# Reordering the loads, the degree count and the layer change of a two-layer graph kernel

## The chip, the cores and the metric

The kernel runs on one core of one Trainium2 chip: TensorE (matmuls into PSUM), VectorE, ScalarE, GpSimd, SyncE, and 16 DMA engines that move data between HBM and SBUF. The metric is the device time of one execution in microseconds (us), lower being better; the measured value is the median of several runs.

## The reference

Two graph layers over 10,000 nodes with 512 features and 2,500 edges (sorted by destination), each edge of one of three relations. All arithmetic is fp32.

```python
h = relu(layernorm(x))                       # layer 0: a GIN layer with relations
out = h @ W_self + b_self
for r in range(3):
    agg = segment_sum(h[src] * (edge_type == r)[:, None], dst)
    out += relu((h + agg) @ W1[r] + b1[r]) @ W2[r] + b2[r]
x = x + out
h = relu(layernorm(x))                       # layer 1: a GCN layer with self loops
deg = 1 + segment_sum(1, dst);  norm = deg**-0.5
agg = segment_sum((h @ W_gcn)[src] * norm[src] * norm[dst], dst)   # loops included
x = x + (agg + b_gcn) @ W_dense + b_dense
```

## The kernel before

**Blocks.** Nodes go in 20 blocks of 500 (`BN`), four columns of 125 partitions (`J`, `P`). Layer 0 writes its result to `mid` in HBM, layer 1 reads it from there.

**fp32 in three passes.** Every matrix product splits both sides into a high part (a rounded copy, made by ScalarE: `high_part` for a weight, L378) and a low part (what is left, subtracted by VectorE: `low_part`, L373), and does three matmuls (`split_product`, L265). The weights are loaded and split once, ahead of and during block 0 (the `head`), in the list `weights`: W_self, W1[0], W2[0], W1[1], W2[1], W1[2], W2[2], numbered 0 to 6.

**The slot table.** At the start VectorE, ScalarE and TensorE turn the edge list into a table: for each block and relation up to 64 slots, each with a source node and a place in the block. `hot` is a 0/1 mask of each edge's block and relation, `before` its running count, `rank` the edge's place in its group, `pick` the 0/1 mask of the place; `slots_of` multiplies `pick` with `pairs` (source and place) into the table. Only when the table is there can GpSimd gather rows of x with an indirect DMA (`gather`, L568): one gather a block and relation, into the one buffer `rows.x`, so the next one waits until VectorE and ScalarE have normalised and split the last (`rows.ready`).

**Layer 0, one block.** `own` multiplies the block by W_self. For each relation TensorE adds the gathered rows by a 0/1 selection (`aggregate`, in halves), VectorE and ScalarE sum and split it (`summed`), and 4 steps of `first` (W1), `hidden` (ScalarE: relu and high part, VectorE: low part) and `second` (W2) follow, 12 steps a block. A `first` or a `second` is 12 matmuls. The order of each engine's work is written out by hand (`body` of each engine, `early`, `body` and `last` of TensorE). While the last 4 steps of a block run, the next block's rows are normalised (`own` of VectorE), transposed (`transpose`) and aggregated.

**The head.** In block 0 each engine's `body` also makes the remaining high and low parts, and the degrees: VectorE builds the masks `hot_q` (bucket) and `hot_p` (row), TensorE multiplies them (`degrees`), and waits for VectorE's copy (`deg_ready`). The SyncE queue issues all loads and stores in the order of its code, and stands still at each of its waits; it stores the transposed W_gcn (`gcn_t`) to HBM for later. GpSimd zeroes four columns of `res` once that store has landed (L554), and SyncE loads the first residual block behind this.

**From layer 0 to layer 1.** The last block has its own TensorE order (`last`): all four last `first` steps, then the product of step 7, then the four last `second` steps output column by output column. Then the two weights of layer 1 are fused into one (W_gcn times W_dense), from `gt_whole` and `dense_whole`, which SyncE loads at L496 and L497. VectorE's `evacuate_late` takes the output columns and makes the low parts of the fusion operands between them. When the last block's rows are in `mid`, GpSimd gathers for blocks 0 and 1 of layer 1 (`gather1`) and adds the bias to the residual (`add_bias`). In layer 1 TensorE alternates between `aggregate1` (transposes and gathered rows, summed in PSUM) of the next block and `multiply` of this one; ScalarE's `own1` rescales a block's rows, `split1` splits gathered rows, `summed1` the sums.

## Time and profile before

| | |
|---|---|
| median of 3 runs | 2054.42 us (2052.61 to 2054.71) |
| the profiled execution | 2055.61 us, of which its span is 2054.1 us |
| TensorE busy | 1996.4 us, 97% of the span |
| VectorE, ScalarE, GpSimd busy | 1198.6, 881.7, 354.3 us |
| mean granted TensorE clock | 0.987 of full |
| DMA | 136.57 MB, 66 GB/s over the span |

The rows shown further down are of this one execution. Engines are PE (TensorE matmuls), DVE (VectorE), ACT (ScalarE), POOL (GpSimd) and SP (SyncE); times are us from the start of the span. An L number is the line in the kernel; many operations share a helper's line. An idle time in square brackets is that of the engine just before the instruction, with the instruction that ended it. The granted clock is 1.00 at 2.4 GHz and 0.50 at 1.2 GHz; over a stretch with both it lies between.

### The profile page before, as it was taken

How to read it: one execution, taken by the hardware profiler on the slowest of the kernel's cores; microseconds unless marked ns; L12 is line 12 of the kernel's file. 1: busy time of each engine (PE TensorE's matmuls, PEld its weight loads, DVE VectorE, ACT ScalarE, POOL GpSimd, SP SyncE). 2: the span in 40 equal slices, each digit the busy share in tenths (PEclk: the TensorE clock that was granted, in tenths of full speed). 3: DMA queues.
4: the chain of work that ended last, by engine and by line, in shares of the span. 5: the costliest groups of instructions: out<-in, count | busy, mean ns of one | idle time of the engine just before them, and what ended most of it. 6: DMA issues, size and time to landing. Idle time of an engine off the chain costs nothing.

```text
span 2054.1 us, 27758 instructions
## 1 busy us (share of the span) xinstructions
PE 1996.4 (97%) x8960; PEld 1615.8 (79%) x8960; DVE 1198.6 (58%) x2472; ACT 881.7 (43%) x1485; POOL 354.3 (17%) x386
## 2 busy tenths in 40 slices
PE   5899999999999999999999999999999995999999
PEld 3688888888888888888888888888888884888887
DVE  5675555555555555556555555565555535778885
ACT  3444353453443534534434345344343434565553
POOL 1011101011011010110110101101101005556552
PEclk8899999999999999999999999999999997999999
DMA  8002202102022022020120220202202106365553
GB/s 268 7 16 60 67 6 66 51 21 66 15 56 67 6 68 57 15 66 19 50 68 7 67 60 12 67 22 47 68 8 67 47 19 153 111 173 168 162 166 119
DMA packets 47136, 136.57 MB, mean 66 GB/s; under 512 B 8742, under 2 KB 8758, under 8 KB 39447
## 3 DMA queue, kind: packets, MB, share of 16 engines
q1 hardware_dynamic: 37436, 115.35, 20.1%
q0 software_dynamic: 9600, 20.59, 3.6%
q8 instruction: 17, 0.28, 0.1%
q14 instruction: 41, 0.34, 0.1%
q10 hardware_dynamic: 42, 0.02, 0.0%
HBM read 104.76 MB, written 42.17 MB: 72 GB/s over the span
## 4 chain that ended last, share of the span: by engine, by line
PE 93%; issue 3%; DMA 2%; DVE 1%; ACT 1%; POOL 0%; SPq 0%; POOLq 0%; ACTq 0%; DVEq 0%
PE out_bank L268 18%; PE out_bank L269 18%; PE out_bank L270 18%; PE hid_bank L268 11%; PE hid_bank L270 10%; PE hid_bank L269 10%; PE sum_bank L1110 3%; PE sum_bank L1101 2%; PE hid_bank L1242 1%; PE sum_bank L1242 1%; PE sum_bank L1235 1%; PE hid_bank L1235 1%; DMA dense_whole<-in_L_gnn_W_dense 1%; DMA res<-mid 0%; DMA rows_x<-in_x,index 0%
## 5 line engine op out<-in xcount | busy, mean ns | idle before, releaser
L268 PE MATMUL hid_bank<-g_hi,w_hi 128*128 128x500 f32 x960 | 377.7, 393 | 0.0
L268 PE MATMUL out_bank<-w_hi,hid_hi 128*125 128x512 f32 x944 | 374.2, 396 | 3.0 <-DVE deg L892 3.0
L270 PE MATMUL hid_bank<-g_hi,w_lo 128*128 128x500 f32 x960 | 374.8, 390 | 0.0
L269 PE MATMUL out_bank<-w_lo,hid_hi 128*125 128x512 f32 x944 | 374.1, 396 | 0.0
L269 PE MATMUL hid_bank<-g_lo,w_hi 128*128 128x500 f32 x960 | 373.8, 389 | 0.0
L270 PE MATMUL out_bank<-w_hi,hid_lo 128*125 128x512 f32 x944 | 372.1, 394 | 0.0
L843 DVE TENSOR_TENSOR hid_lo<-hid_bank,hid_hi 128x500 fp32r<-128x500 f32 x236 | 160.1, 678 | 351.8 <-ACT hid_hi L679 351.8
L669 ACT ACTIVATE g_hi<-sum_bank 128x500 fp32r<-128x500 f32 x240 | 140.6, 589 | 318.4 <-DVE sum_bank L832 318.4
L268 PE MATMUL out_bank<-ws_hi,g_hi 128*125 128x512 f32 x640 | 254.1, 397 | 6.9 <-DVE g_lo L946 5.4
L675 ACT ACTIVATE hid_bank<-hid_bank,b_col 128x500 f32<-128x500 f32 x240 | 155.6, 649 | 242.7 <-PE hid_bank L270 242.7
L270 PE MATMUL out_bank<-ws_hi,g_lo 128*125 128x512 f32 x640 | 253.8, 397 | 0.0
L269 PE MATMUL out_bank<-ws_lo,g_hi 128*125 128x512 f32 x640 | 252.7, 395 | 0.0
L832 DVE TENSOR_TENSOR sum_bank<-sum_bank,ht 128x500 f32<-128x500 f32 x240 | 152.6, 681 | 140.3 <-PE sum_bank L1110 140.3
L574 POOL COPY index<-slots_sb 128x1 int32 (+1 forms) x60 | 11.0, 183 | 1263.1 <-DVE rows_xr L177 1262.1
L268 PEld LDWEIGHTS hid_bank<-g_hi,w_hi 128*128 128x128 f32 x960 | 180.9, 188 | 44.1 <-issue 7.7
L268 PEld LDWEIGHTS out_bank<-w_hi,hid_hi 128*125 128x125 f32 x944 | 175.3, 186 | 46.7 <-DVE deg L892 3.2
L270 PEld LDWEIGHTS out_bank<-w_hi,hid_lo 128*125 128x125 f32 x944 | 175.5, 186 | 45.6
L270 PEld LDWEIGHTS hid_bank<-g_hi,w_lo 128*128 128x128 f32 x960 | 180.4, 188 | 36.8
L269 PEld LDWEIGHTS hid_bank<-g_lo,w_hi 128*128 128x128 f32 x960 | 180.5, 188 | 36.5
L269 PEld LDWEIGHTS out_bank<-w_lo,hid_hi 128*125 128x125 f32 x944 | 175.2, 186 | 43.1
L835 DVE TENSOR_TENSOR g_lo<-sum_bank,g_hi 128x500 fp32r<-128x500 f32 x240 | 151.8, 674 | 8.6 <-ACT g_hi L669 0.2
L679 ACT ACTIVATE hid_hi<-hid_bank 128x500 fp32r<-128x500 f32 x236 | 138.8, 588 | 25.1
(196 smaller groups left out, 2423.8 us busy)
## 6 DMA issues: line engine op xcount, KB each, us to landing
res<-mid SPq DMA_DIRECT2D x20, 903.0 KB
h<-in_x SPq DMA_DIRECT2D x20, 896.0 KB
res<-in_x SPq DMA_DIRECT2D x20, 896.0 KB
mid<-res SPq DMA_DIRECT2D x19, 903.0 KB
out<-res SPq DMA_DIRECT2D x19, 896.0 KB
w_whole<-in_L_gnn_W SPq DMA_DIRECT2D x6, 1024.0 KB, 14.7
res<-mid SPq DMA_DIRECT2D x20, 104.8 KB
h<-in_x SPq DMA_DIRECT2D x20, 104.0 KB
```

Source lines behind the costliest of these rows:

```text
L268: pe.matmul(bank, s_hi, m_hi, start=start, stop=False)
L269: pe.matmul(bank, s_hi, m_lo, start=False, stop=False)
L270: return pe.matmul(bank, s_lo, m_hi, start=False, stop=stop)
L669: act.activation(g_hi[r][:, c, :], sum_bank[c % 2][:, 0:BN], ACT.Copy).then_inc(g_high, 1)
L675: act.activation(z, z, ACT.Relu, bias=b1_col[:, s:s + 1]).then_inc(z_relued, 1)
L679: act.activation(late_hi[s % KC] if late else hid_hi[s % 2][:, :], z, ACT.Copy).then_inc(z_high, 1)
L832: dve.tensor_tensor(bank, bank, ht[:, c, :], ALU.add).then_inc(agg_added, 1)
L835: dve.tensor_tensor(g_lo[r][:, c, :], sum_bank[c % 2][:, 0:BN], g_hi[r][:, c, :].bitcast(F32), ALU.subtract).then_inc(g_ready, 1)
L843: dve.tensor_tensor(lo, hid_bank[s % 2][:, 0:BN], hi.bitcast(F32), ALU.subtract)\
L1101: mm = pe.transpose(sum_bank[c % 2][:, j * P:(j + 1) * P], h[:, j, c * 128:(c + 1) * 128], ident[0:P, 0:P])
L1110: mm = pe.matmul(sum_bank[c % 2][:, 0:BN], rows.xr[:, c * 128:(c + 1) * 128], rows.select[:, :], start=True, stop=True)
L1235: mm = pe.matmul(u_bank[c][:, j * P:(j + 1) * P], h[:, j, c * 128:(c + 1) * 128], ident[0:P, 0:P], start=(j == 0), stop=False, is_transpos ...
```

## The change

Loads and gathers. SyncE issues the load of W_gcn behind that of W_self, and stops ahead of the load of W1[2] until the first two gathers have landed; the store of the transposed W_gcn and the first residual load come behind that. GpSimd's wait for that store moves behind the first two gathers. The transposes of W_gcn go to other PSUM banks, and two of the four behind the slot matmuls. The masks of the table change their layout, with the edges innermost. In block 0 the second gather's statistics come ahead of hidden step 0, and the weights' parts 3, 4 and 6 move within `body`.

Degrees. `hot_p` and `hot_q` move into the buffer of relation 0's input, free after step 3; they are built behind hidden steps 4 and 7, the degree matmuls come behind W1 step 8 and TensorE's wait for them behind the next product. GpSimd copies the degree column behind the next gather.

Layer change. The fusion operands are loaded ahead of the wait for step 7's W2 product. In `last` that product comes behind W1 step 8, not 11. ScalarE and VectorE take the fusion operands first, ahead of block 0's rescaling and of the first output column. In layer 1 block 1's residual is loaded earlier, its rescaling comes behind the first sums, and the first bias add waits for the sums' low parts.

```diff
-            pairs = sb("pairs", [P, EJ, 2, W], F32, at)
-            hot = sb("hot", [P, EJ, W], BF16, at)
-            hot_q = sb("hot_q", [P, EJ, NB * J], BF16, at)
+            pairs = sb("pairs", [P, 2, W, EJ], F32, at)
+            hot = sb("hot", [P, W, EJ], BF16, at)
...
-            hot_p = sb("hot_p", [P, EJ, P], BF16, at)
...
+                ranks = sb("ranks", [P, W, EJ], F32, at)
+            with ExitStack() as at:
+                hot_p, hot_q = sb("hot_p", [P, EJ, P], BF16, at), sb("hot_q", [P, EJ, NB * J], BF16, at)
             g0 = half("g_hi0"), half("g_lo0")
...
-            p_fuse, p_deg = hid_bank, sum_bank[0]
+            p_bias, p_fuse, p_deg = hid_bank, out_bank[2:], sum_bank[0]
...
@@ SyncE
-                    sp.dma_start(gcn[:, :, :], w_gcn.rearrange("(k p) n -> p k n", p=128)).then_inc(gcn_in, 16)
                     for i, (w, whole, _, _) in enumerate(weights):
+                        if i == 1:
+                            sp.dma_start(gcn[:, :, :], w_gcn.rearrange("(k p) n -> p k n", p=128)).then_inc(gcn_in, 16)
+                        if i == 5:
+                            sp.wait_ge(rows.gathered, 32)
                         sp.dma_start(whole, w.rearrange("(k p) n -> p k n", p=128)).then_inc(w_in[i], 16)
...
                     sp.wait_ge(g_ready, KC * R * NB)
+                    sp.dma_start(gt_whole[:, :, :].rearrange("p k n -> p (k n)"), gcn_t_dram).then_inc(fuse_in, 16)
+                    sp.dma_start(dense_whole[:, :, :], w_dense.rearrange("(k p) n -> p k n", p=128)).then_inc(fuse_in, 16)
                     sp.wait_ge(c_done, J * (STEPS * NB - KC + 2))
                     load1(0, 0)
-                    sp.dma_start(gt_whole[:, :, :].rearrange("p k n -> p (k n)"), gcn_t_dram).then_inc(fuse_in, 16)
-                    sp.dma_start(dense_whole[:, :, :], w_dense.rearrange("(k p) n -> p k n", p=128)).then_inc(fuse_in, 16)
...
+                    load1(1, 1)
                     sp.wait_ge(rows1[R - 1].gathered, 16)
                     sp.wait_ge(fused_up, KC)
-                    for i in range(1, RES):
+                    for i in range(2, RES):
                         load1(i, i)
@@ GpSimd
-                    pool.wait_ge(gt_stored, 16)
-                    pool.memset(res[:, :, D:XW], 0.0).then_inc(cleared, 1)
                     pool.wait_ge(rounds_ready, 1)
...
-                        pool.wait_ge(dinv_ready, 1)
                         pool.tensor_tensor(res[:, :, 0:D], res[:, :, 0:D],
                                            bias[0:P, :].unsqueeze(1).to_broadcast([P, J, D]), ALU.add)
+
+                    def degrees(b):
+                        pool.wait_ge(dinv_ready, 1)
                         pool.tensor_copy(res[:, :, DINV], dinv[:, bass.ds(J * b, J)]).then_inc(biased, 1)

                     gather(0, True)
                     gather(1)
+                    pool.wait_ge(gt_stored, 16)
+                    pool.memset(res[:, :, D:XW], 0.0).then_inc(cleared, 1)
                     with pool.Fori(0, NB - 1) as b:
                         gather(R * b + 2)
                         residual(b)
                         gather(R * b + 3)
+                        degrees(b)
                         gather(R * b + 4)
...
                     pool.wait_ge(biases_copied, 2)
+                    pool.wait_ge(u_ready, KC)
                     add_bias(0, 0)
@@ ScalarE
                         hidden(b, 1)
+                        if head:
+                            act.wait_ge(tables_done, 1)
+                            high_part(act, 3)
...
                         hidden(b, 6)
+                        if more_blocks:
+                            nodes.root_on_scalar(act, b + 1)
                         if head:
                             high_part(act, 6)
-                        if more_blocks:
-                            nodes.root_on_scalar(act, b + 1)
...
-                            own1(0, 0, 0)
                             act.wait_ge(fuse_in, 32)
                             act.activation(gt_hi[:, :, :], gt_whole[:, :, :], ACT.Copy).then_inc(fuse_high, 1)
                             act.activation(dense_hi[:, :, :], dense_whole[:, :, :], ACT.Copy).then_inc(fuse_high, 1)
+                            own1(0, 0, 0)
...
-                    high_part(act, 0)
-                    nodes.relu_on_scalar(act, 0, h)
-                    for k in range(KC):
+                    def gcn_transposed(k):
                         act.wait_ge(gt_up, k + 1)
                         act.activation(gcn_t[:, k, :], p_fuse[k % 2][:, :], ACT.Copy).then_inc(gt_copied, 1)
+                    nodes.root_on_scalar(act, 0)
+                    nodes.relu_on_scalar(act, 0, h)
+                    act.wait_ge(biases_up, 2)
+                    act.activation(bias2[:, :], p_bias[1][:, :], ACT.Copy).then_inc(biases_copied, 1)
+                    high_part(act, 0)
                     transposed(0, 0, None, u_bank)
+                    transposed(0, 1, None, u_bank)
+                    gcn_transposed(0)
+                    gcn_transposed(1)
                     high_part(act, 1)
-                    transposed(0, 1, None, u_bank)
+                    gcn_transposed(2)
+                    gcn_transposed(3)
                     high_part(act, 2)
...
                     act.wait_ge(t_done1, KC)
+                    summed1(0, 0)
                     own1(1, 0, 1)
-                    summed1(0, 0)
@@ VectorE
-                            if j == 1:
+                            if j == 0:
                                 dve.wait_ge(fuse_high, 1)
...
-                            if j == 2:
+                            if j == 1:
                                 dve.wait_ge(fuse_high, 2)
...
                         hidden(b, 1)
-                        if head:
-                            low_part(dve, 3)
                         summed(R * b + 1, 1, 0)
                         hidden(b, 2)
                         if head:
-                            one_hot(hot_q, iota_q, NB * J, qidx)
+                            low_part(dve, 3)
...
-                            dve.wait_ge(deg_up, 1)
-                            dve.tensor_scalar(deg[:, :], p_deg[0:P, 0:NB * J], 1.0, None, ALU.add).then_inc(deg_ready, 1)
+                            low_part(dve, 4)
                         hidden(b, 4)
                         if head:
-                            low_part(dve, 4)
+                            dve.wait_ge(z_done, KC)
+                            one_hot(hot_q, iota_q, NB * J, qidx)
...
                         hidden(b, 7)
                         if head:
-                            low_part(dve, 6)
+                            one_hot(hot_p, iota_p, P, prt).then_inc(hots_ready, 1)
                         if more_blocks:
                             stats(R * (b + 1))
                         hidden(b, 8, not more_blocks)
+                        if head:
+                            dve.wait_ge(deg_up, 1)
+                            dve.tensor_scalar(deg[:, :], p_deg[0:P, 0:NB * J], 1.0, None, ALU.add).then_inc(deg_ready, 1)
+                            low_part(dve, 6)
+                            degrees_on_vector()
...
-                    link(dve.tensor_tensor(pick[:, :, 0, 0:W], before[:, :, :].rearrange("p w i -> p i w"), hot[:, :, :], ALU.mult))
-                    link(dve.tensor_reduce(rank[:, :], pick[:, :, 0, 0:W], AX.X, ALU.add))
+                    link(dve.tensor_tensor(ranks[:, :, :], before[:, :, :], hot[:, :, :], ALU.mult))
+                    link(dve.tensor_reduce(rank[:, :], ranks[:, :, :].rearrange("p w i -> p i w"), AX.X, ALU.add))
...
                     low_part(dve, 2)
+                    stats(1)
                     hidden(0, 0)
-                    stats(1)
                     rows.split_on_vector(dve, 1)
@@ TensorE
                         first(b, 4, head)
-                        if head:
-                            degrees()
                         second(b, 3)
...
                         first(b, 8, head)
+                        if head:
+                            degrees()
                         second(b, 7)
+                        if head:
+                            pe.wait_ge(deg_ready, 1)
                         transpose(b + 1, 0)
...
                         early(b)
-                        for s in range(STEPS - KC, STEPS):
+                        first(b, STEPS - KC)
+                        second(b, STEPS - KC - 1)
+                        for s in range(STEPS - KC + 1, STEPS):
                             first(b, s)
-                        second(b, STEPS - KC - 1)
                         pe.wait_ge(hid_ready, STEPS * (b + 1) + 2)
...
-                                           pairs[:, i, :, :].rearrange("p a w -> p (a w)"),
+                                           pairs[:, :, :, i].rearrange("p a w -> p (a w)"),
...
-                        mm = pe.matmul(p_rank[0:P, 0:W], tri_16[:, :], hot[:, i, :], start=(i == 0), stop=(i == EJ - 1))
+                        mm = pe.matmul(p_rank[0:P, :], tri_16[:, :], hot[:, :, i], start=(i == 0), stop=(i == EJ - 1))
...
                     slots_of(0)
+                    transpose_gcn(2)
+                    transpose_gcn(3)
```

## Rows read from the trace of the kernel before

**Rows 1.** Waits of TensorE, whole run: who for whom: us, times, longest.

```profile
PE sum_bank L1110 <- DVE rows_xr L177: 15.2, 2, 13.8
...
PE sum_bank L1110 <- DVE g_lo L835: 1.6, 1, 1.6
```

**Rows 2.** Timeline of TensorE in the head: start, duration, instruction, idle before it.

```profile
28.58 4.63 PE L1271 MATMUL out_bank<-pairs,pick 125*128 125x120 f32 x40
...
54.27 1.20 PE L1110 MATMUL sum_bank<-rows_select,rows_xr 128*128 128x500 f32 x2 [13.76 <-DVE rows_xr L177]
...
63.18 0.46 PE L268 MATMUL hid_bank<-g_hi,w_hi 128*128 128x500 f32 x1
...
94.02 0.79 PE L268 MATMUL out_bank<-w_hi,hid_hi 128*125 128x512 f32 x1 [3.05 <-DVE deg L892]
...
122.67 1.02 PE L1101 MATMUL sum_bank<-ident,h 125*128 125x125 f32 x8
```

**Rows 3.** Stretches: busy us (instructions) of each engine, granted clock, DMA share, GB/s.

```profile
10.00:26.00 16.00, 11.39 (x33) 5.86 (x32) 15.57 (x26) 7.94 (x12) 0.00 (x0) 0.86 1.05 387
94.02:100.12 6.10, 6.10 (x14) 4.77 (x15) 2.88 (x2) 3.83 (x5) 0.00 (x0) 0.50 0.00 0
1540.00:1643.00 103.00, 103.00 (x457) 83.34 (x456) 56.33 (x142) 38.58 (x68) 11.19 (x11) 1.00 0.21 57
```

**Rows 4.** Timeline of VectorE in the head.

```profile
16.11 2.56 DVE L1034 TENSOR_TENSOR pick<-before,hot 125x1200 f32<-125x1200 f32 x1
18.70 1.40 DVE L1035 TENSOR_REDUCE rank<-pick 125x20 f32<-125x1200 f32 x1
...
23.02 3.03 DVE L985 TENSOR_TENSOR pick<-iota_s,rank 125x640 f32<-125x640 f32 x4
...
26.86 2.28 DVE L376 TENSOR_TENSOR ws_lo<-ws_whole,ws_hi 128x2048 fp32r<-128x2048 f32 x1
33.24 0.22 DVE L992 TENSOR_SCALAR empty<-out_bank 128x60 f32<-128x60 f32 x1 [4.10 <-PE out_bank L1271]
...
49.23 0.69 DVE L163 BATCH_NORM_STATS2 rows_small<-rows_x 128x6 f32<-128x512 f32 x1 [10.70 <-DMA rows_x<-in_x,index]
...
86.03 2.76 DVE L978 TENSOR_TENSOR hot_p<-iota_p,prt 125x2500 bf16<-125x2500 f32 x1
```

**Rows 5.** Timeline of GpSimd in the head.

```profile
37.10 0.11 POOL L554 MEMSET res<- 125x16 f32 x1 [31.51 <-DMA gcn_t_dram<-gcn_t]
...
39.54 1.19 POOL L577 DMA_INDIRECT rows_x<-in_x,index  x1 [0.97 <-POOL index L574]
```

**Rows 6.** Landing of the gathers of the first 140 us.

```profile
DMA to landing us min/median/max: 3.2/3.3/9.6
```

**Rows 7.** Groups by line: busy us, mean ns, idle before.

```profile
L843 DVE TENSOR_TENSOR hid_lo<-hid_bank,hid_hi 128x500 fp32r<-128x500 f32 x236 | 160.1, 678 | 351.8 <-ACT hid_hi L679 351.8
...
L675 ACT ACTIVATE hid_bank<-hid_bank,b_col 128x500 f32<-128x500 f32 x240 | 155.6, 649 | 242.7 <-PE hid_bank L270 242.7
```

**Rows 8.** Timeline of TensorE at the layer change.

```profile
1710.98 0.79 PE L268 MATMUL sum_bank<-dense_hi,gt_hi 128*128 128x512 f32 x1 [9.76 <-DVE dense_lo L855]
...
1742.16 0.78 PE L268 MATMUL out_bank<-ws_hi,g_hi 128*125 128x512 f32 x1 [5.40 <-DVE g_lo L946]
```

**Rows 9.** Timeline of ScalarE at the layer change.

```profile
1704.99 1.89 ACT L730 ACTIVATE dense_hi<-dense_whole 128x2048 fp32r<-128x2048 f32 x1
...
1736.17 2.93 ACT L742 ACTIVATE h<-res 125x512 f32<-125x512 f32 x4 [7.52 <-DMA res<-mid]
```

**Rows 10.** Timeline of VectorE at the layer change.

```profile
1708.65 2.27 DVE L855 TENSOR_TENSOR dense_lo<-dense_whole,dense_hi 128x2048 fp32r<-128x2048 f32 x1
...
1727.31 5.70 DVE L177 TENSOR_TENSOR rows_xr<-rows_y,rows_xr 64x512 fp32r<-64x512 f32 x1 [0.17 <-ACT rows_xr L195]
```

**Rows 11.** Timeline of SyncE at the layer change.

```profile
1715.86 1.70 SPq L506 DMA_DIRECT2D mid<-res  x2
```

**Rows 12.** Timeline of GpSimd at the layer change.

```profile
1719.46 1.05 POOL L611 DMA_INDIRECT rows_x<-mid,index  x1 [12.01 <-issue]
```

More of the change, by code:

```diff
@@ L600, in _ @@
                     residual(NB - 1)
+                    degrees(NB - 1)
                     def gather1(b, place):
@@ L693, in body @@
                         if head:
-                            act.wait_ge(deg_ready, 1)
-                            act.activation(root[:, :], deg[:, :], ACT.Sqrt).then_inc(root_ready, 1)
                             high_part(act, 5)
                             act.wait_ge(gt_stored, 16)
-                            act.wait_ge(biases_up, 2)
                         summed(R * b + 2, 2, 0, (z_done, STEPS * b + 1))
@@ L712, in body @@
                         hidden(b, 8, not more_blocks)
+                        if head:
+                            act.wait_ge(deg_ready, 1)
+                            act.activation(root[:, :], deg[:, :], ACT.Sqrt).then_inc(root_ready, 1)
                         if more_blocks:
@@ L772, in _ @@
                     act.wait_ge(hot_ready, 1)
-                    act.activation(before[:, :, :], hot[:, :, :].rearrange("p i w -> p w i"), ACT.Copy)\
-                        .then_inc(hot_copied, 1)
+                    act.activation(before[:, :, :], hot[:, :, :], ACT.Copy).then_inc(hot_copied, 1)
                     act.wait_ge(cols_up, 1)
@@ L797, in _ @@
                     more.on_scalar(act, rounds, 0, sum_bank, g_hi[0])
+                    rows.stats_on_scalar(act, 1)
                     hidden(0, 0)
-                    rows.on_scalar(act, 1)
-                    act.wait_ge(tables_done, 1)
-                    high_part(act, 3)
+                    rows.split_on_scalar(act, 1)
                     body(0, True, True)
@@ L902, in body @@
                         hidden(b, 6)
-                        if head:
-                            degrees_on_vector()
                         if more_blocks:
@@ L1026, in _ @@
                     dve.wait_ge(counts_up, 1)
-                    link(dve.tensor_tensor(before[:, :, 0], before[:, :, 0], p_rank[0:P, 0:W], ALU.add))
+                    link(dve.tensor_tensor(before[:, :, 0], before[:, :, 0], p_rank[0:P, :], ALU.add))
                     sums = before[:, :, :].rearrange("p w i -> p (w i)")
@@ L1170, in early @@
                         first(b, 4, head)
-                        if head:
-                            degrees()
                         second(b, 3)
@@ L1195, in body @@
                         first(b, 8, head)
+                        if head:
+                            degrees()
                         second(b, 7)
+                        if head:
+                            pe.wait_ge(deg_ready, 1)
                         transpose(b + 1, 0)
@@ L1285, in _ @@
                     pe.wait_ge(consts, 2)
[L1286 removed]
+                    pe.matmul(p_bias[0][:, :], ones[0:R + 1, :], bias_rows[:, :], start=True, stop=True).then_inc(biases_up, 1)
                     pe.wait_ge(dense_in, 16)
@@ L1289, in _, with transpose_gcn @@
                     for k in range(KC):
-                        pe.matmul(p_fuse[1][:, :], bg_col[:, k:k + 1].to_broadcast([128, 128]), dense[:, k, :],
+                        pe.matmul(p_bias[1][:, :], bg_col[:, k:k + 1].to_broadcast([128, 128]), dense[:, k, :],
                                   start=(k == 0), stop=False)
-                    pe.matmul(p_fuse[1][:, :], ones[0:1, :], bias2[0:1, :], start=False, stop=True).then_inc(biases_up, 1)
+                    pe.matmul(p_bias[1][:, :], ones[0:1, :], bias2[0:1, :], start=False, stop=True).then_inc(biases_up, 1)
+                    def transpose_gcn(k):
+                        if k >= 2:
+                            pe.wait_ge(gt_copied, k - 1)
+                        for m in range(KC):
+                            mm = pe.transpose(p_fuse[k % 2][:, m * 128:(m + 1) * 128], gcn[:, m, k * 128:(k + 1) * 128],
+                                              ident[:, :])
+                        mm.then_inc(gt_up, 1)
                     pe.wait_ge(scanned, 1)
@@ L1296, in _ @@
                     pe.wait_ge(gcn_in, 16)
-                    for k in range(KC):
-                        if k >= 2:
-                            pe.wait_ge(gt_copied, k - 1)
-                        else:
-                            pe.wait_ge(biases_copied, k + 1)
-                        for m in range(KC):
-                            mm = pe.transpose(p_fuse[k % 2][:, m * 128:(m + 1) * 128], gcn[:, m, k * 128:(k + 1) * 128],
-                                              ident[:, :])
-                        mm.then_inc(gt_up, 1)
+                    transpose_gcn(0)
+                    transpose_gcn(1)
                     pe.wait_ge(nodes.ready, J)
```

25 lines of the change are left out of this document (11 added, 14 removed).

## The prediction

> **What bounds it.** I read the waits of TensorE over the whole run first. All of over 1 us lie in the first 95 us and between 1701 and 1742 us; the longest is the first aggregation's, for the gathered rows [rows 1]. In the steady stretch TensorE is busy without a gap, 457 matmuls in 103 us, 0.225 us each, so a product of 12 takes about 2.75 us [rows 3]. The change can therefore act at two places only: the head (to the transposes of block 1, at 122.67 [rows 2]) and the passage from layer 0 to layer 1 (to the first output product, at 1742.16 [rows 8]). What lies behind a place moves with it.
>
> Next came TensorE's timeline in the head [rows 2]: the reader is to see 13.76 us of waiting ahead of 54.27. VectorE's [rows 4] shows what was late: it stood 10.70 us for the first gather's data. GpSimd's [rows 5] says why: its memset, queued ahead of that gather, waited 31.51 us for the store of the transposed W_gcn, so the gather was issued only at 39.54. The landings [rows 6] end it: 9.6 us at most, against 3.3 in the middle, with the residual and block-1 loads, which the same memset released, in flight beside it.
>
> **The head, up to the first aggregation.** The gather now needs only the slot table (ready at S; 33.97 before, 33.24 plus three small operations, 0.73 [rows 4]). On VectorE the rank product read at a stride of 80 bytes and took 2.56 for 1200 values; the reduction behind it read in order, 1.40 [rows 4]. Now the product reads in order and the reduction at that stride. No row has a strided reduction: at best 1.40, by the nearest strided row 2.56. I take 2.56; product and reduction swap prices and the masks still start at 23.02. The lower bound starts them 1.2 earlier. The Trainium skill (SBUF — State Buffer, section "Door 1: The DMA port swizzle") says that an access pays when it leaves its 16-byte line, so that 4 fp32 values is as far as one strides for free; the 2.56 agrees. By that rule the masks start when they did; without it, 1.2 earlier.
>
> The low part of W_self then ends at 29.14 (26.86 + 2.28 [rows 4]). What changes is TensorE: its 40 slot passes, 4.63 us from 28.58 [rows 2], no longer queue behind all transposes of W_gcn, which waited for ScalarE. They start with the first quarter of the masks at 23.8 and end at 28.4 at full clock, 33.1 at half; from 10 to 26 the granted clock was 0.86 on average, so part of that was at the lower level [rows 3]. I take 29.8, nearer the fast row, hence S = 30.5; bounds 28.7 and 33.8. The gather: index copy and issue 1.4 (the row from memset to issue has 2.4 [rows 5]), landing 3.3, since the four weights ahead have landed by 28 (1.05 MB at 387 GB/s is 2.7 us [rows 3]) and SyncE holds back the other two and all behind them. Then 5.0 of normalising (49.23 to 54.27 [rows 2, 4]). The rows are ready at 40.4, not 54.2.
>
> From there to the first W1 product it took 8.91 us (54.27 to 63.18 [rows 2]) for 28 matmuls that need 6.3 at full rate; with a shorter wait ahead I take 7.8 (bounds 6.7 and 8.9): 48.2 instead of 63.18, **15.0 gained**.
>
> **The rest of the head.** From 63.18 to 122.67 are 59.5 us, of which 9.0 were lost: 1.4 for the second gather's rows and 1.6 behind a late low part [rows 1], 3.05 for the degrees, and 2.9 behind it, because 14 matmuls from 94.02 ran at a granted clock of 0.50, the 1.2 GHz level, and took 6.10 instead of 3.16 [rows 2, 3]. So the work is 50.5. The first two waits go: the second gather lands at 44.8 and its statistics come ahead of hidden 0; the low part of W1[1] goes behind hidden 2. The degree masks move behind hidden 4 and hidden 7, and there I expect a new wait. The second gather releases two weights and the store on SyncE (8.1 us of transfer, about 2 to complete: 55.7); behind the store stand GpSimd's memset and the third gather, which meets 2 MB of loads again, so 9.6: it lands at 66.9. From there VectorE and ScalarE hand the work to and fro: statistics to the root 1.7, hidden 3 1.3, splitting 1.4, high part 1.9, low part 2.3, hidden 4 0.7, bucket masks 1.8 (2.76 scaled by 1600/2500 values [rows 4]), half a sum 2.7, hidden 5 1.3, low part 2.3, half a sum 2.7, hidden 6 1.1, block 1's variance 3.1, root 0.2, high part 1.9, hidden 7 2.0, row masks 2.8. (A hidden step is two copies of 0.65 and a subtraction of 0.68 [rows 7], less what overlaps; splitting is two copies; half a sum is four operations of 0.68; a high part is the 1.89 of its shape [rows 9]; statistics are 0.69 per 512 values [rows 4].) That is 31.2, so the masks are done at 98.1. TensorE is there after 16 products, four aggregations of 0.45 and some 0.9 of small waits: 48.2 + 44.0 + 1.8 + 0.9 = 94.9. It waits 3.2, much as it did for the degrees, and I charge the same 2.9 of low clock. Lost now: 0.9 + 3.2 + 2.9 = 7.0, against 9.0: **2.0 gained**. Head 17.0: block 1's transposes at 105.7.
>
> Moved at no cost: the loads of W1[2] and W2[2] (wanted 25 us after they land), the store, the residual and block-1 loads (used after 85), all queued on SyncE behind its new wait; the gcn load, one transfer later, covered by the bias products (2.7 without them); VectorE's wait for relation 0's products, long past when it is reached; the degree column, on GpSimd behind the next gather, which no longer waits for it.
>
> **The passage.** TensorE ended layer 0 at 1701.2 (1710.98 less 9.76 [rows 8]). Its 48 late products took 11.2, so they began at 1690.0. The product that covered hidden 11 now comes earlier; hidden 11 stands bare: 2 x 0.65 + 0.68 [rows 7] + hand-overs = **2.2 lost**. The late products end at 1703.4. The fusion operands are issued after step 7's product, six products before 1690.0: 1673.5; 5.4 of transfer and 2 to complete give 1681. ScalarE is free at 1691.3, its two copies of 1.89 [rows 9] end at 1695.1; VectorE: low part, one evacuation with statistics (1.4), low part of 2.27 [rows 10], done at 1699.2. So the wait of 9.76 goes and the fusion starts 7.6 earlier. The evacuations now end behind the last product, not behind dense_lo: from 1710.92 the chain to SyncE's small store took 4.94 with two evacuations [rows 10, 11]; with one it is 3.6: 1707.0, not 1715.86, and layer 1's gathers start at 1710.6, not 1719.46 [rows 12]. Fusion ends at 1714.6, its last high copy at 1715.2. Three tiles on ScalarE at 1.4 end at 1719.4; subtraction and aggregation 1.6; the sums' copies and subtractions 3.0: the first output product at 1724.0, or 1724.5 as the block-1 load, now issued ahead of the gathers, slows them a little. Two things stood there before: a row subtraction of 5.70 instead of 0.69, held while GpSimd added the bias [rows 10], which now waits for the sums (behind it on GpSimd stand gathers wanted 9 us later); and block 1's rescaling, 7.52 behind its load [rows 9], ahead of the sums on ScalarE. **17.6 gained.** The bias add now meets block 1's tiles and may cost 1.5; the first output product ran slow by about as much.
>
> Sum: 17.0 + 17.6 = 34.6. The profiled execution took 2055.6, its span 2054.1, the median of the runs 2054.4; against the median that is **2019.8**.
>
> **Rivals.** (a) VectorE keeps up and the masks are ready: no degree wait, no slow stretch, 6.1 less: 2013.7. For it: a chain of 17 steps can easily be 3 us shorter. Against: two high parts stand ahead of hidden steps in it. (b) GpSimd's residual add runs from about 63; VectorE starts a low part near 62. If the add comes first, the low part is held as the row subtraction was, 5.0 more [rows 10], some of it slack: the chain is 4.6 later, 2024.4. The Trainium skill (GPSIMD Engine Reference, section "Specifications") names this contention: with VectorE instructions that take two SBUF inputs. A low part is one; the held row agrees. (c) The passage's new gap of 2.2 brings the low clock (2.9) and the gathers land 2 later: 2024.7. (d) The change doesn't do what it says: the 9.6 belongs to the first gather itself, not to the loads beside it: 6.3 later, 2026.1. Against: the median is 3.3. (e) Slower: the slot passes now stream their columns at the 80-byte stride. A pass took 0.116 (4.63 / 40). Each further 0.1 us puts S 4 us later; the whole gain is gone at 1 us a pass, 9 times the row; at 10 times it is 2062. VectorE's strided row cost 1.8 times, which would give 2023.5.
>
> **Chances.** Forecast 0.52, (a) 0.17, (b) 0.12, (c) 0.10, (d) 0.05, (e) with a loss 0.02, a larger gain 0.02. The forecast's own spread is 2016 to 2023.5. Reaching past (a), (c) and (d), with S's bounds inside, gives 2011 to 2027. Within 0.2% (4 us, about what a measurement of this kernel can tell from no change) 0.02, slower 0.02, faster 0.96.
>
> **What would show it.** The first gather landing 3.3 after an issue near 32; the first aggregation near 40; a wait of about 3 ahead of the degree matmuls; none for dense_lo, but 2.2 ahead of the late products; in layer 1 the first output product 34 earlier than 1742. The forecast is wrong if the slot table comes after 34, or if TensorE waits for the masks not at all or for over 6.

## The result and the profile after

The changed kernel takes 2028.5 us (median of 4 runs, 2027.0 to 2029.5) against 2053.6 for the kernel before on the same chip: a ratio of 0.9875, 95% interval 0.9859 to 0.9891. It is faster, by 25 us where 34.6 were forecast, and its time lies 1.5 above the upper end of the range, 2027. The profiled executions have spans of 2026.9 and 2054.1; these 27.2 us can be followed in the traces.

TensorE's timeline in the changed kernel, head and layer change (start, duration, instruction, idle before it; line numbers are the changed kernel's):

```profile
24.16 10.37 PE L1290 MATMUL out_bank<-pairs,pick 125*128 125x120 f32 x40 [1.52 <-DVE pick L1001]
...
45.34 1.20 PE L1127 MATMUL sum_bank<-rows_select,rows_xr 128*128 128x500 f32 x2 [3.48 <-DVE rows_xr L175]
...
53.51 0.46 PE L266 MATMUL hid_bank<-g_hi,w_hi 128*128 128x500 f32 x1
...
103.14 2.33 PE L1202 MATMUL sum_bank<-hot_q,hot_p 125*125 125x80 bf16 x20 [1.99 <-DVE hot_p L994]
...
110.31 1.02 PE L1118 MATMUL sum_bank<-ident,h 125*128 125x125 f32 x8
...
1679.68 0.49 PE L266 MATMUL out_bank<-w_hi,g_hi 128*125 128x512 f32 x1 [2.07 <-DVE g_lo L860]
...
1692.50 0.39 PE L266 MATMUL sum_bank<-dense_hi,gt_hi 128*128 128x512 f32 x1
...
1707.81 1.20 PE L1261 MATMUL sum_bank<-rows_select,rows_xr 128*128 128x500 f32 x2 [2.10 <-DVE rows_xr L175]
...
1714.79 0.78 PE L266 MATMUL out_bank<-ws_hi,g_hi 128*125 128x512 f32 x1 [2.60 <-DVE g_lo L962]
```

Against [rows 2] the first aggregation comes 8.9 earlier, the first W1 product 9.7, block 1's transposes 12.4. Against [rows 8] the fusion starts 18.5 earlier, without a wait, and the first output product 27.4. Block 1's 12.4 are in that, so the layer change gave 15.0. Forecast were 17.0 in the head and 17.6 at the layer change; measured are 12.4 and 15.0, less 0.2 lost behind them.

The first row holds the surprise. The 40 slot passes took 4.63 [rows 2] and now take 10.37. They begin early, as meant (24.16, not 28.58), and end late (34.53, not 33.21). VectorE's timeline shows what that does to the slot table:

```profile
16.36 1.40 DVE L1051 TENSOR_TENSOR ranks<-before,hot 125x1200 f32<-125x1200 f32 x1
17.80 2.56 DVE L1052 TENSOR_REDUCE rank<-ranks 125x20 f32<-125x1200 f32 x1
...
23.27 3.03 DVE L1001 TENSOR_TENSOR pick<-iota_s,rank 125x640 f32<-125x640 f32 x4
...
34.56 0.22 DVE L1008 TENSOR_SCALAR empty<-out_bank 128x60 f32<-128x60 f32 x1 [5.18 <-PE out_bank L1290]
...
40.29 0.69 DVE L161 BATCH_NORM_STATS2 rows_small<-rows_x 128x6 f32<-128x512 f32 x1 [0.44 <-DMA rows_x<-in_x,index]
```

Compare with [rows 4]: product and reduction have swapped their prices and the masks start within 0.25 of where they did. The table is done at 35.29, 1.3 later than before and 4.8 later than forecast. The gather is issued at 36.89, not 39.54 [rows 5], and its data end VectorE's wait 3.4 later, where it landed 9.6 after its issue before [rows 6]. So the 8.9 gained up to the first aggregation came from the issue and the landing alone, while the table itself lost; the other 3.4 of the head come behind the first aggregation.

The stretches of the changed kernel say when TensorE's clock was low (each row: the stretch, its length, TensorE's busy us and instructions, granted clock, DMA share, GB/s):

```profile
24.00:34.50 10.50, 10.35 (x42) 1.00 0.29 106
...
106.00:111.00 5.00, 5.00 (x19) 0.60 0.02 5
1679.00:1684.00 5.00, 4.32 (x12) 0.66 0.01 2
...
1708.00:1712.00 4.00, 4.00 (x12) 0.64 0.94 244
1714.00:1718.00 4.00, 3.21 (x8) 0.57 0.78 214
```

The slow slot passes ran at the full granted clock, the 2.4 GHz level: the clock does not explain them. Behind the waits of 1.99 for the degree masks, of 2.07 for hidden 11 and of 2.1 and 2.6 in layer 1, part of the work ran at the 1.2 GHz level (0.60, 0.66, 0.64 and 0.57 on average over these stretches).

### The profile page after: what moved, and what is told of

It is laid out like the page before. It is cut to its first block, busy times and chain, and to the rows that moved or that the text cites. A ratio compares the mean times of both kernels' runs of the same rounds, so it can differ in the third digit from the quotient of the medians.

```text
span 2026.9 us, 27756 instructions
## 1 busy us (share of the span) xinstructions
PE 2000.3 (99%) x8960; PEld 1617.5 (80%) x8960; DVE 1194.4 (59%) x2472; ACT 880.5 (43%) x1485; POOL 357.7 (18%) x386
## 4 chain that ended last, share of the span: by engine, by line
PE 95%; DVE 2%; ACT 1%; DMA 1%; issue 0%; SPq 0%; POOL 0%; POOLq 0%; DVEq 0%; ACTq 0%
PE out_bank L266 18%; PE out_bank L267 18%; PE out_bank L268 18%; PE hid_bank L266 11%; PE hid_bank L268 11%; PE hid_bank L267 10%; PE sum_bank L1127 3%; PE sum_bank L1118 2%; PE sum_bank L1261 1%; PE hid_bank L1261 1%; PE sum_bank L1254 1%; PE hid_bank L1254 1%; PE out_bank L1290 1%; DMA h<-in_x 0%; DVE w_lo L374 0%
```

## The experiments

Each kernel's ratio is to the kernel before, measured on the same chip. The changed kernel itself was not measured again, so differences of a few us between two changed kernels are read from the traces.

**Edges outermost again.** Only the layout of masks and pairs goes back.

```diff
-pairs = sb("pairs", [P, 2, W, EJ], F32, at)
-hot = sb("hot", [P, W, EJ], BF16, at)
+pairs = sb("pairs", [P, EJ, 2, W], F32, at)
+hot = sb("hot", [P, EJ, W], BF16, at)
...
-           pairs[:, :, :, i].rearrange("p a w -> p (a w)"),
+           pairs[:, i, :, :].rearrange("p a w -> p (a w)"),
```

> The changed kernel with the masks and pairs of the slot table laid out as before (edges outermost, so TensorE streams the pairs in order); everything else as changed. Theory (the 80-byte stride of the streamed pairs is what the slot passes pay for): a pass costs 0.116 us again instead of 0.26, the passes end about 1.2 after the last quarter of the masks, the slot table is there at 29.5 to 30.5 instead of 35.29, the first aggregation at about 40 instead of 45.34, block 1's transposes about 5 earlier than 110.31, and the time is about 2023.5. Rival A (the passes are slow because they run while VectorE writes the masks beside them): passes stay at 0.26 and the time at 2028.5. Rival B (something behind the slot table sets the start as well, such as the W_self products or the landing): the table is 5 earlier but the time gains less than 2.

Measured: 2021.6, ratio 0.985 (0.9836 to 0.9863). TensorE's timeline:

```profile
23.94 6.35 PE L1289 MATMUL out_bank<-pairs,pick 125*128 125x120 f32 x40 [2.77 <-DVE pick L1001]
...
41.10 0.72 PE L1126 MATMUL sum_bank<-rows_select,rows_xr 128*128 128x500 f32 x2 [3.50 <-DVE rows_xr L175]
...
104.72 1.02 PE L1117 MATMUL sum_bank<-ident,h 125*128 125x125 f32 x8
...
1674.10 0.49 PE L266 MATMUL out_bank<-w_hi,g_hi 128*125 128x512 f32 x1 [2.07 <-DVE g_lo L860]
...
1685.45 0.39 PE L266 MATMUL sum_bank<-dense_hi,gt_hi 128*128 128x512 f32 x1
```

The masks were being written beside the passes here too, so rival A falls. The table is done at 31.06, a little later than expected, because this time the clock was low for part of the passes (0.50 from 26 to 28). The first aggregation comes 4.2 earlier than in the changed kernel; so much is shown to belong to the passes. Block 1's transposes come 5.6 earlier, the other 1.4 being a shorter low clock behind the degrees. They come 17.95 earlier than before, where the prediction said 17.0: with the passes it assumed, its head holds.

The time fell by 6.9, 2 more than expected. The layer change, which this edit does not touch, gave the rest: behind the same wait of 2.07 the late products took 11.35 here and 12.8 in the changed kernel, where the clock was low.

**The layout alone**, in the kernel before (the same edit the other way).

> The kernel before with only the masks and pairs of the slot table laid out edges innermost, as the change has them. There the slot passes start only when all masks are written. Theory (stride): 40 passes take about 10.4 instead of 4.63, the slot table comes at about 39.8 instead of 33.97, which is just past the 39.54 at which the first gather was issued, so the gather is some 2 later: 2055 to 2058. Rival A (masks being written beside the passes): passes stay at 4.6, time 2053.6 within 2.

Measured: 2053.8, ratio 0.9997 (0.9988 to 1.0006). The passes took 10.31 with all masks long written, so the price is the layout's own. The time, though, did not move, against the expectation (2055 to 2058); the passes kept to the theory and the time to the rival's figure. The gather was issued 3.0 later, at 42.56, but landed 7.8 after its issue instead of 9.6; the loads beside it were issued from 37.2 on in both kernels, so they were further on. The first aggregation came 1.2 later (55.51). By block 1's transposes 0.9 of that had gone, with less low clock behind the degrees, and the wait for dense_lo was 8.9 instead of 9.76. In the kernel before the slow passes are mostly hidden; the change uncovered them by taking away what the gather waited for.

**The stride by itself.** The pairs of two, four or ten edges stand side by side, so the streamed values are 8, 16 or 40 bytes apart.

```diff
-pairs = sb("pairs", [P, 2, W, EJ], F32, at)
+pairs = sb("pairs", [P, EJ // G, 2, W, G], F32, at)
...
-           pairs[:, :, :, i].rearrange("p a w -> p (a w)"),
+           pairs[:, i // G, :, :, i % G].rearrange("p a w -> p (a w)"),
```

> The changed kernel with the pairs of two edges side by side: TensorE streams them at a stride of 8 bytes; VectorE writes them in 20 operations of 120 values, so the masks start later and only the cost of a slot pass counts. Theory (one fetch brings 16 bytes, so that two values of one fetch are enough for the full rate): 0.116 to 0.13, as in order. Rival (any gap between values costs the same): 0.22 to 0.26, as at 16 and 80 bytes. The Trainium skill (SBUF: State Buffer, on its 16-byte lines) says that two accesses to a line are enough for the full rate, which is the first.

> The changed kernel with the pairs of four edges side by side, so that TensorE streams them at a stride of 16 bytes (80 in the changed kernel, 4 in the kernel before); VectorE writes them in 10 operations of 240 values instead of 2 of 1200, so the masks start later. Only the cost of a slot pass counts. Theory (each value is fetched by itself once the stride is 16 bytes or more): 0.26 as at 80 bytes. Rival (the cost grows with the distance): clearly under 0.2.

> The changed kernel with the pairs of ten edges side by side: TensorE streams them at a stride of 40 bytes; VectorE writes them in 4 operations of 600 values. At 16 bytes a pass took 0.222 and at 80 bytes 0.26. Theory (beyond one fetch a value the distance matters little): 0.22 to 0.26, whatever the granted clock is meanwhile. Rival (the cost follows the distance): under 0.2.

Measured, one run each: 2028.5, 2026.5 and 2029.3; VectorE's longer writing is in these times. What counts is the duration of one pass in ns (min/median/max, then first and last start). In order, in the kernel before:

```profile
L1271 PE MATMUL out_bank<-pairs,pick x40: 271/275/275, 28.6 to 32.9; 125*128 125x120 f32 x40
```

At 8 bytes:

```profile
L1292 PE MATMUL out_bank<-pairs,pick x40: 270/274/568, 27.2 to 33.2; 125*128 125x120 f32 x40
```

At 16 bytes:

```profile
L1292 PE MATMUL out_bank<-pairs,pick x40: 391/395/567, 25.7 to 34.2; 125*128 125x120 f32 x40
```

At 40 bytes:

```profile
L1292 PE MATMUL out_bank<-pairs,pick x40: 392/392/461, 24.5 to 32.9; 125*128 125x120 f32 x40
```

At 80 bytes, in the changed kernel:

```profile
L1290 PE MATMUL out_bank<-pairs,pick x40: 439/439/490, 24.2 to 34.1; 125*128 125x120 f32 x40
```

The reader is to see steps, not a slope: 8 bytes cost nothing, 16 and 40 cost the same 120 ns more, 80 another 45. What makes 80 dearer than 40 is not shown. So at 8 and at 40 bytes the theory was right; at 16 neither the theory (0.26, as at 80) nor the rival (under 0.2).

A duration is not the spacing, as passes overlap. From first to last start, divided by 39, the spacing is 0.110 us in order, 0.218 at 16 bytes, 0.215 at 40 and 0.254 at 80; 40 times the difference between 80 bytes and in order is about the 5.74 by which 10.37 exceeds 4.63. In the 8-byte kernel the clock was low for the first passes (0.50 from 28 to 30), so its spacing is not compared; its 40 passes took 6.21, against 6.35 in order in the edges-outermost kernel, which had a low clock for part of them too. VectorE's 20 operations for the pairs, instead of 2, made its masks 3.1 later, and the table still came earlier than at 80 bytes (its first operation at 33.49 instead of 34.56).

What the strided pass costs does not change with the clock. Stretches as above, the passes in order (edges outermost at the lower clock, then the combined kernel further down at the full one):

```profile
26.00:28.00 2.00, 2.00 (x11) 0.50 0.47 169
...
26.00:28.00 2.00, 2.00 (x21) 1.00 0.58 209
```

At 16 bytes, at the lower and at the full clock:

```profile
26.00:28.00 2.00, 2.00 (x11) 0.50 0.52 183
...
32.00:34.00 2.00, 2.00 (x11) 1.00 0.00 0
```

At 0.50 the stride of 16 bytes costs nothing on top; at 1.00 it takes away what the clock gives.

The change made a second stream of TensorE stride, that of the 20 rank matmuls (60 bf16 columns, now 40 bytes apart). There it cost next to nothing, 2.38 us instead of 2.30, so a stride is to be priced for its own matmul.

**Step 7's product last.**

```diff
-first(b, STEPS - KC)
-second(b, STEPS - KC - 1)
-for s in range(STEPS - KC + 1, STEPS):
+for s in range(STEPS - KC, STEPS):
     first(b, s)
+second(b, STEPS - KC - 1)
```

> The changed kernel with step 7's W2 product back behind W1 step 11 in the last block, all else as changed. Theory (that place bares hidden step 11, a wait of 2.07, and the granted clock at half behind it costs about 1.6): both go, the fusion starts about 3.7 earlier, 2025 against 2028.5. Rival (block 0's residual load, which waits for that product, comes 8 later and is late for ScalarE's rescaling, or the fusion then waits for its operands): the wait moves and the gain is under 1.5, or a loss.

Measured: 2024.5, ratio 0.9859 (0.9844 to 0.9874). TensorE's timeline:

```profile
108.72 1.02 PE L1118 MATMUL sum_bank<-ident,h 125*128 125x125 f32 x8
...
1686.93 0.39 PE L266 MATMUL sum_bank<-dense_hi,gt_hi 128*128 128x512 f32 x1
...
1703.47 1.20 PE L1260 MATMUL sum_bank<-rows_select,rows_xr 128*128 128x500 f32 x2 [3.33 <-DVE rows_xr L175]
...
1710.87 0.49 PE L266 MATMUL out_bank<-ws_hi,g_hi 128*125 128x512 f32 x1 [2.04 <-DVE g_lo L962]
```

Counted from block 1's transposes, the fusion starts 4.0 earlier than in the changed kernel (1578.2 against 1582.2 behind them), 0.3 more than expected: wait and low clock are gone, and the clock is 1.00 from 1674 to 1686. The low clock does not follow that wait each time: three kernels with the changed order here (edges outermost, and further down no hold and layer 1's order undone) had the same wait of 2.07, then late products of 11.3 and a start of the fusion at 1580.7. So the place of the product costs 2.5, and the other 1.5 is the clock. At the first output product 2.3 are left. The wait moved, as the rival had it, but to the gathered rows (3.33 instead of 2.10), not to the residual. The rest of the span's 3.9 is the head, 1.6 earlier by the clock behind the degrees alone.

**Degree matmuls behind step 7's product.**

```diff
-degrees()
 second(b, 7)
+degrees()
 pe.wait_ge(deg_ready, 1)
```

> The changed kernel with the degree matmuls behind the product of step 7 instead of ahead of it, so that they no longer wait for the row masks but their copy by VectorE is bare. Theory (the 1.99 wait ahead of the degree matmuls and the half clock behind it, about 3.5, are lost at that place): the wait goes, the bare copy costs about 1, block 1's transposes come 2.5 to 4.5 earlier than 110.31: 2024 to 2026. Rival (any gap there, of the copy too, brings the half clock): within 1.5 of 2028.5.

Measured: 2027.0, ratio 0.9864 (0.9849 to 0.9879). TensorE's timeline:

```profile
105.11 1.30 PE L1202 MATMUL sum_bank<-hot_q,hot_p 125*125 125x80 bf16 x20
...
108.15 1.07 PE L1118 MATMUL sum_bank<-ident,h 125*128 125x125 f32 x8 [1.74 <-DVE deg L926]
```

The wait for the masks went and one of 1.74 for VectorE's copy came, where 1 was expected. The time does not decide between theory (2024 to 2026) and rival (within 1.5 of 2028.5). From the first W1 product to block 1's transposes are 53.3 instead of 56.8, 3.5 less; but kernels with the change's own order here took from 53.8 to 57.2 in these runs, as the clock fell or held. The gain is between 0.5 and 4, and up to the first W1 product this kernel was 1.35 behind the changed one.

**No hold on SyncE.** The wait for the first two gathers ahead of the load of W1[2] is left out.

```diff
-if i == 5:
-    sp.wait_ge(rows.gathered, 32)
```

> The changed kernel without SyncE's wait for the first two gathers, so that the loads of W1[2] and W2[2] follow the others at once and the store of the transposed W_gcn comes some 25 us earlier. Theory (the first gather's landing of 9.6 in the kernel before came from the loads in flight beside it): the two loads end near 32.5, ahead of the gather's issue at 36.9; only the store (1.05 MB, 2.7 us) meets it, so it lands 4 to 6 after its issue instead of 3.3 and the head starts 1 to 2.5 later; later on the memset waits less than 13.7. Time 2028 to 2031. Rival (the landing does not depend on what is in flight): 3.3 again, and 2028.5 within 1.

Measured: 2026.4, ratio 0.9868 (0.9852 to 0.9883). The first gather, with the 1 MB store beside it, lands 4.3 after its issue (3.3 in the changed kernel, 9.6 with 2 MB of loads beside it [rows 6]):

```profile
DMA to landing us min/median/max: 4.3/4.3/4.3
```

So the landing belongs to what is in flight beside the gather; rival (d) of the prediction falls. The first W1 product comes 0.6 later than in the changed kernel, and a wait of 0.8 further on in the head does not occur. The time missed the expectation (2028 to 2031), on the fast side; 1.5 of that is the clock behind the wait for hidden 11, as said above. No gain from the hold is to be seen.

**Head only.** The whole layer change is undone.

> The changed kernel with the whole layer change undone (place of step 7's product, loads of the fusion operands and of block 1's residual, order of ScalarE's and VectorE's work there, wait of the bias add); the head and the degrees stay changed. Theory (two places that add up: of the 27.2 us by which the span got shorter, 12.4 come from the head and 14.8 from the layer change): 2041 to 2042.5, with the 9.8 wait for dense_lo and the row subtractions of over 5 us back. Rival (the passage's gain hangs on the head's, or the head's on chance in the clock): over 2 away from 2041.5.

Measured: 2042.1, ratio 0.9944 (0.993 to 0.9957). The two places add up. TensorE's waits (who for whom: us, times, longest) show the one for dense_lo of [rows 8] again, and a long one for the third tile's rows, behind the held subtraction of [rows 10]:

```profile
PE sum_bank L266 <- DVE dense_lo L870: 9.3, 1, 9.3
...
PE sum_bank L1258 <- DVE rows_xr L175: 6.1, 1, 6.1
```

**Layer 1's order undone**, the rest of the layer change kept.

```diff
-load1(1, 1)
 sp.wait_ge(rows1[R - 1].gathered, 16)
 sp.wait_ge(fused_up, KC)
-for i in range(2, RES):
+for i in range(1, RES):
...
-pool.wait_ge(u_ready, KC)
 add_bias(0, 0)
...
-summed1(0, 0)
 own1(1, 0, 1)
+summed1(0, 0)
```

> The changed kernel with three parts of the layer change undone: the first bias add no longer waits for the sums' low parts, block 1's rescaling stands ahead of the first sums again, and its residual load comes behind the gathers; the place of step 7's product and the early fusion operands stay. Theory (the held row subtraction of the kernel before is one of two terms of the layer change): the fusion still starts 82.2 us behind the first late... that is, as early as in the changed kernel, but a row subtraction takes over 5 again and the first output product comes 4 to 6 later: 2032 to 2034.5. Rival (with the fusion early, GpSimd's add meets other work and the order is worth nothing): 2028.5 within 1.5.

Measured: 2033.0, ratio 0.9901 (0.9886 to 0.9917). (The 82.2 in the expectation is a slip, and nothing follows from it.) VectorE's third row subtraction is held again while GpSimd adds the bias, as in [rows 10]:

```profile
1705.88 5.68 DVE L175 TENSOR_TENSOR rows_xr<-rows_y,rows_xr 64x512 fp32r<-64x512 f32 x1 [0.17 <-ACT rows_xr L193]
```

TensorE's timeline:

```profile
1689.96 0.39 PE L266 MATMUL sum_bank<-dense_hi,gt_hi 128*128 128x512 f32 x1
...
1717.84 0.79 PE L266 MATMUL out_bank<-ws_hi,g_hi 128*125 128x512 f32 x1 [4.19 <-DVE g_lo L960]
```

From the start of the fusion to the first output product are 27.9 instead of 22.3. So of the passage's 15.0 some 5.6 come from these three parts together.

**Combined.** Edges outermost, step 7's product last, degree matmuls later; the same edits.

> The changed kernel with three things together: pairs and masks with the edges outermost, step 7's product last, the degree matmuls behind step 7's product. Theory (the three losses are at three places and add): block 1's transposes at 102 to 103.5, the fusion starts without a bare hidden step, 2017 to 2019. Rival (they share a cover, such as the clock or VectorE's chain, and what one gives the next takes): 2020 or more, no better than the edges-outermost kernel alone at 2021.6.

Measured: 2018.25, ratio 0.9827 (0.9813 to 0.984), clear of the changed kernel's interval. TensorE's timeline:

```profile
24.31 4.72 PE L1287 MATMUL out_bank<-pairs,pick 125*128 125x120 f32 x40 [2.26 <-DVE pick L1001]
...
101.77 1.70 PE L1117 MATMUL sum_bank<-ident,h 125*128 125x125 f32 x8 [1.74 <-DVE deg L926]
...
1697.60 0.72 PE L1258 MATMUL sum_bank<-rows_select,rows_xr 128*128 128x500 f32 x2 [2.55 <-DVE rows_xr L175]
...
1704.40 0.49 PE L266 MATMUL out_bank<-ws_hi,g_hi 128*125 128x512 f32 x1 [2.04 <-DVE g_lo L962]
```

The passes are back at 4.72, the head is 8.5 earlier than the changed kernel's, and the time is in the expected range, so the three losses are separate ones. It is 10.3 below the changed kernel's; the medians of the three edits taken one by one gave 6.9, 4.0 and 1.5, together 12.4, but part of these was the clock, as said above.

**Combined, with block 1's residual load behind the gathers.**

```diff
-load1(1, 1)
 sp.wait_ge(rows1[R - 1].gathered, 16)
+load1(1, 1)
```

> The combined kernel with block 1's residual load behind layer 1's first gathers instead of ahead of them. Theory (that load, 1 MB, is in flight beside the gathers and makes the rows late): TensorE's wait for the gathered rows falls from 2.55 to about 1.5, and the time by about 1, 2017.2 against 2018.25. Rival (the rows wait for ScalarE and VectorE, not for the landing): the wait stays and the time is the same within 0.5, or block 1's rescaling is late and it loses up to 2.

Measured: 2017.9, ratio 0.9823 (0.981 to 0.9837). The rows come earlier, as the theory has it, but the time is that of the combined kernel:

```profile
1696.11 0.71 PE L1258 MATMUL sum_bank<-rows_select,rows_xr 128*128 128x500 f32 x2 [0.72 <-DVE rows_xr L175]
...
1702.62 0.49 PE L266 MATMUL out_bank<-ws_hi,g_hi 128*125 128x512 f32 x1 [2.62 <-DVE g_lo L962]
```

The first output product is 1.8 earlier, and the span only 0.1 shorter. From 1700 to 1715 the load now runs beside the next block's rows; TensorE was busy 11.7 us there, 11.9 with the load ahead, though it reached its first product sooner, and the clock from 1705 to 1710 was 0.85 instead of 1.00. This fits a gain given back in the next block, but the share of the load in it was not separated.

## Why the prediction was wrong, step by step

**The failed step** is "They start with the first quarter of the masks at 23.8 and end at 28.4 at full clock, 33.1 at half; ... I take 29.8, nearer the fast row, hence S = 30.5; bounds 28.7 and 33.8." Start and order were right. The prediction's own sign, a slot table after 34, came true: 35.29. The price of a pass was that of passes that streamed their columns in order, 0.116; the change makes them stride by 80 bytes, and a pass then takes 0.26, 2.24 times as long. Neither bound held this, since both came from the same 40 passes at two clocks. The mechanism stood in the text only as rival (e), at 1.8 times and with little weight. At 2.24 times its own rule (S 4 us later for each 0.1 us) makes S 5.8 later. Measured is 4.8, as the 29.8 already allowed 1.4 for a lower clock that did not come. The first aggregation is 4.9 later than forecast and block 1's transposes 4.6; with the edges outermost they were 0.7 later and 1.0 earlier. So the passes are the head's miss, to within a us of clock.

The prediction looked at this very stride for VectorE, and there its number was exact (2.56). It did not carry it over to TensorE. What the Trainium skill says (SBUF — State Buffer, section "Door 1: The DMA port swizzle") is that two hits in a 16-byte line are enough for full bandwidth and a new line each time is not. The passes agree: 274 at 8 bytes, 395 at 16. The prediction also had from it that 4 fp32 values is as far as one strides for free; for TensorE's stream the measurement decides otherwise: a stride of 2 values (8 bytes) is free, one of 4 (16 bytes) is not.

**The rest of the head** held. (Of the recorded sum, 30.5 + 1.4 + 3.3 + 5.0 is 40.2, not 40.4.) Masks at 23.02: 23.27. Issue 1.4 behind the table: 1.6. Landing 3.3: 3.3. Rows 5.0 later: 5.0. From the aggregation 7.8 to the first W1 product: 8.2. From there 57.5 to block 1's transposes: 56.8. The degree wait was 1.99, not 3.2, and came with slow matmuls as forecast. Of rival (b) only a trace is to be seen: GpSimd's residual add, from 69.03 to 74.16, met no low part but a selection mask of VectorE, which took 1.52 instead of 0.48.

**The layer change** missed by 2.6 of 17.6, by rival (c), which was given 0.10. The bare hidden 11 cost 2.07 (forecast 2.2), but the late products behind it then took 12.8 instead of 11.2, the first of them at the lower clock. This part hung on chance: of the eight kernels here with that wait, five had the lower clock behind it (12.8 to 12.9) and three kept the full one (11.3). From the start of the fusion to the first output product it was 22.3 instead of 21.1. ScalarE stood for the gathered rows:

```profile
1705.54 0.81 ACT L191 ACTIVATE rows_y<-rows_x 128x512 f32<-128x512 f32 x1 [1.26 <-DMA rows_x<-mid,index]
```

The forecast had allowed 0.5 for it. And behind TensorE's wait for the rows, 2.10, the aggregations ran at the lower clock (1.03 each at first, 0.61 later). That dense_lo no longer sets the start and that the bias add must wait was right; the two kernels with these parts undone bring back 9.3 and 5.68.

**Sum.** 4.6 in the head, 2.6 at the layer change, 0.2 behind it: 7.4 of span. The further 1.3 against the forecast is that the medians lie 25.9 apart (2054.4, the median that the forecast was set against, to 2028.5), the two profiled spans 27.2.

## What to carry to other kernels

A layout has a reader on each engine: when an edit makes one access contiguous, list every other access to the tile, TensorE's streamed operand first, and price the one that now strides. A strided pass that was hidden may stand on the path as soon as the wait in front of it goes, so price it at the new place, not at the old one. And a short wait of TensorE is to be charged with the slower clock that can follow it, as a chance and not as a certainty: at the layer change the place that brought 2.07 of waiting cost 4.0 at the start of the fusion with the lower clock, and 2.5 without; at the first output product 2.3 of the 4.0 were left.

## What the runs showed of the hardware

- TensorE, one pass streaming 120 fp32 columns from SBUF (median duration): 275 ns in order, 274 at a stride of 8 bytes, 395 at 16, 392 at 40, 439 at 80. The pass at 16 or 80 bytes does not follow the clock: at 80 bytes the 40 passes took 10.37 at 1.00 throughout, and 10.37 again in the kernel with step 7's product last, where the clock was 0.54 and 0.60 for 4 us of them; at 16 bytes 11 matmuls fall into 2 us at 0.50 and at 1.00 alike. In order they took 4.72 at 1.00 and 6.35 when the clock was 0.50 for part.
- VectorE's reduction at an 80-byte stride takes 2.56 for 1200 fp32 values, 1.40 in order, exactly as its product does.
- The same head code, from the first W1 product to block 1's transposes, took 53.8 to 57.2 in eight kernels with the same order of work there. Where the two were compared (the changed kernel, and that with step 7's product last), the difference of 1.6 lay in the matmuls behind the degree wait: 2.33 against 1.35 for the degree matmuls, at the lower clock or not.
